# A ring of five stacks, projections a step ahead, weight loads spread over the sublayers, and the band mask of every other head added on VectorE

**Profile.** How to read it: one execution, slowest core, us unless ns; L and a number is a source line. 1 busy time by engine, 2 the same in 40 slices (tenths; PEclk the granted TensorE clock), 3 DMA queues, 4 the chain that set the end, 5 groups by cost and what they waited for, 6 DMA issues and landing times. The chain is left out here.

```text
span 1607.5 us, 28520 instructions
## 1 busy us (share of the span) xinstructions
PE 1297.7 (81%) x9212; PEld 1058.4 (66%) x9212; DVE 1032.0 (64%) x2837; ACT 795.2 (49%) x1946; POOL 591.6 (37%) x973
## 2 busy tenths in 40 slices
PE   1788978899499999999564788864916899779998
PEld 1677755799378888887343566643914777658887
DVE  3666745346487777778586678853335676478776
ACT  1244544110487777777351444542301454457886
POOL 5355650000254444444334010126055666632222
PEclk9998979799699999999786889986956999789999
DMA  6432300000730000000005323201113333022120
GB/s 209 54 47 44 41 2 1 1 1 1 244 98 5 4 5 4 1 2 1 0 1 136 47 46 46 41 11 42 35 35 50 51 51 44 2 54 61 52 60 14
DMA packets 63101, 66.14 MB, mean 41 GB/s; under 512 B 8219, under 2 KB 55260, under 8 KB 62316
## 3 DMA queue, kind: packets, MB, share of 16 engines
q1 hardware_dynamic: 61196, 60.71, 17.9%
q0 software_dynamic: 1760, 3.61, 1.0%
HBM read 31.42 MB, written 12.58 MB: 27 GB/s over the span
## 5 line engine op out<-in xcount | busy, mean ns | idle before, releaser
L2700 POOL TENSOR_SCALAR L_pn<-L_pn,L_rs 128x256 f32<-128x256 f32 x128 | 138.6, 1083 | 191.8 <-DVE L_rs L2722 189.1
L565 DVE TENSOR_REDUCE L_mx<-bank 128x2 f32<-128x384 f32 x256 | 138.9, 552 | 84.4 <-PE bank L322 83.1
L444 ACT ACTIVATE L_pt<-bank 128x384 f32<-128x384 f32 x256 | 124.7, 492 | 131.2 <-PE bank L333 123.4
L507 POOL TENSOR_SCALAR_AFFINE_SELECT L_pt<-L_pt 128x254 f32<-128x254 f32 x256 | 105.1, 411 | 133.7 <-ACT L_pt L444 132.2
L322 PE MATMUL bank<-L_k_stack,L_q_stack 128*128 128x192 f32 x512 | 138.4, 357 | 0.0
L2656 ACT ACTIVATE L_pn<-bank,L_nm 128x256 f32<-128x256 f32 x256 | 119.4, 474 | 23.3 <-DVE L_nm L2745 23.3
L312 PE MATMUL bank<-window_mask,identb 128*128 128x384 bf16 x256 | 92.0, 359 | 48.1 <-DMA L_k_stack<-L_parts 22.4
L2124 DVE TENSOR_TENSOR F_hl<-F_hs,F_hh 128x512 fp32r<-128x512 f32 x128 | 102.1, 823 | 36.1 <-ACT F_hh L2061 35.8
L333 PE MATMUL bank<-L_q_stack,L_k_stack 128*128 128x192 f32 x512 | 106.1, 294 | 6.0 <-DMA L_q_stack<-L_sh 5.6
L1084 DVE TENSOR_REDUCE L_mx<-bank 128x2 f32<-128x512 f32 x128 | 85.5, 681 | 35.2 <-PE bank L799 34.6
L513 POOL TENSOR_SCALAR_AFFINE_SELECT L_pt<-L_pt 128x254 f32<-128x254 f32 x256 | 105.0, 411 | 0.0
(11 more groups left out here) (453 smaller groups left out, 3657.9 us busy)
## 6 DMA issues: line engine op xcount, KB each, us to landing
L_q_stack<-L_parts SPq DMA_DIRECT2D x144, 64.0 KB
L_k_stack<-L_parts SPq DMA_DIRECT2D x144, 64.0 KB
expert_rows<-clear_row SPq DMA_DIRECT2D x8, 1024.0 KB, 10.5
F_gb<-gate_rows SPq DMA_DIRECT2D x32, 256.0 KB, 4.1
L_ct<-in_ctxT SPq DMA_DIRECT2D x32, 128.0 KB, 3.3
place_early<-in_F_W SPq DMA_DIRECT2D x2, 2048.0 KB, 10.7
place_middle<-in_F_W SPq DMA_DIRECT2D x2, 2048.0 KB, 14.1
place_early<-in_F_W SPq DMA_DIRECT2D x1, 1536.0 KB
```

The source lines that it names most:

```text
L444: act.activation(pt[:, n % PR, :, :], src, ACT.Exp, scale=scale).then_inc(p_ready, 1)
L507: g.affine_select(out=far, in_=far, compare_op=ALU.is_ge, fill=0.0, base=-1, pattern=[[WINDOW, TPB], [-1, P - 1]], channel_multiplier=1).t ...
L565: v.tensor_reduce(mx[:, u % 2, h, :], NPS[n % 2][:, 0:TPB * W].rearrange("p (t n) -> p t n", t=TPB), AX.X, ALU.max).then_inc(max_ready, 1)
L2700: g.tensor_scalar(pn[:, n % 4, 0, :], pn[:, n % 4, 0, :], rs[:, n % 4, 0:1], None, ALU.mult).then_inc(norm0_ready, 1)
```

**Old kernel.**

- time, median of 3 runs: 1613.3 us (1612.61 to 1616.3)
- profiled execution: 1609.27 us, its span in the trace 1607.5 us
- mean granted TensorE clock: 0.895 of full speed
- busy share of the span: TensorE 81%, VectorE 64%, ScalarE 49%, GpSimd 37%
- first and last mask matmul of the two banded layers: 44.4 us and 1372.6 us
- roped attention, its largest groups: between about 840 and 1080 us
- bytes moved by DMA: 66.14 MB, mean 41 GB/s

**Reference program.**

```python
q, k, v = heads(query @ Wq.T + bq), heads(key @ Wk.T + bk), heads(value @ Wv.T + bv)
scores = einsum('bhqd,bhkd->bhqk', q, k) / sqrt(8)
local = abs(idx[:, None] - idx[None, :]) <= 64
scores = where(local, scores, -inf)
ctx = einsum('bhqk,bhkd->bhqd', softmax(scores), v)          # layer 2: no band, rotary keys
x = x + tanh(g) * (ctx @ Wo.T + bo)                           # then a layer norm and the feed-forward
```

**Change tried.** RING goes from 4 to 5 in the banded and roped attentions. The parts of q and k get two buffers, the projection and its split are made one step earlier, and each slot of the ring has its own semaphore. In each step SyncE now issues the shift rows of the last step first, then the stack of two steps ahead, then up to two loads of weights for a later sublayer. Weight loads are no longer all issued at the start: each sublayer's large matrices are cut into chunks and issued during an earlier sublayer, in a place in SBUF that is free by then. In the banded layers the odd heads lose their mask matmul; for them VectorE replaces one reduction over 2 x 192 columns by two instructions that add the mask and reduce. The clearing of the spent semaphores moves behind GpSimd's memsets, and two slots of k are cleared in the first step. The roped attention has the same edits but those of the mask.

```diff
-RING = 4
+RING = 5
...
-def banded_attention(c, L, w, gate):
+def banded_attention(c, L, w, gate, next_loads):
...
-    stack_loads = lambda u: 16 * (7 * (u // 2 + 1) - min(u // 2 + 1, RING // 2))
+    stack_loads = lambda u: 16 * sum(7 if n >= RING else 6 for n in range(u % RING, u + 1, RING))
...
-        parts = sb("parts", [P, 4, S], F32R)
+        parts = sb("parts", [P, 2, 4, S], F32R)
...
+        banded_scores = sb("banded_scores", [P, TPB, W], BF16)
         batch = lambda b: slice(TPB * b, TPB * (b + 1))
+        masked_by_max = lambda h: h % 2 == 1
...
-                            src = parts[hf * 64:hf * 64 + 64, part, :].bitcast(F32)
+                            src = parts[hf * 64:hf * 64 + 64, b % 2, part, :].bitcast(F32)
                             sp.dma_start(dst[DH * term:DH * (term + 1), r, :, :].bitcast(F32),
-                                         src).then_inc(stacked[u % 2], 16)
+                                         src).then_inc(stacked[u % RING], 16)
...
                 for t in range(U + 2):
                     if t % 2 == 0 and t // 2 + 2 < B:
                         load_ctx(t // 2 + 2)
-                    if t >= 1 and t + 1 < U:
-                        stack(t + 1)
                     if t >= 1 and t - 1 < U:
                         shift(t - 1)
+                    if t + 2 < U:
+                        stack(t + 2)
+                    for s, dst, src in next_loads[2 * t:2 * t + 2]:
+                        sp.dma_start(dst, src).then_inc(s, 16)
...
                     need(pe, split_q, 4 * b)
-                    need(pe, sh_ready, 4 * (b - 1))
+                    need(pe, sh_ready, 4 * b - 6)
...
                     need(pe, max_ready, n - 1)
                     if h == 0:
-                        pe.wait_ge(stacked[u % 2], stack_loads(u))
-                    put_mask(NPS[n % 2])
+                        pe.wait_ge(stacked[u % RING], stack_loads(u))
+                    masked = not masked_by_max(h)
+                    if masked:
+                        put_mask(NPS[n % 2])
                     for t in range(TPB):
                         m = pe.matmul(NPS[n % 2][:, t * W:(t + 1) * W], QS[:, r, h, t * P:(t + 1) * P],
-                                      KS[:, r, h, lo[t]:lo[t] + W], start=False, stop=True,
+                                      KS[:, r, h, lo[t]:lo[t] + W], start=not masked, stop=True,
                                       skip_group_check=True)
                     m.then_inc(n_ready, 1)
...
                     pe.wait_ge(max_ready, (u + 1) * HU)
                     need(pe, sh_ready, 2 * u)
-                    if u % 2 == 0:
-                        pe.wait_ge(split_q, 4 * min(B, u // 2 + 2))
-                    else:
+                    if u == 0:
+                        pe.wait_ge(split_q, 8)
+                    elif u % 2 == 1:
+                        pe.wait_ge(split_q, 4 * min(B, (u + 3) // 2 + 1))
                         pe.wait_ge(va_ready, min(B, (u + 1) // 2 + 1))
...
                 project_qk(0)
                 project_v(0)
+                project_qk(1)
...
-                            if even and t // 2 + 1 < B:
-                                project_qk(t // 2 + 1)
+                            if not even and (t + 3) // 2 < B:
+                                project_qk((t + 3) // 2)
...
                 def split_q_high(b):
                     act.wait_ge(proj_q, b + 1)
-                    if b >= 1:
-                        act.wait_ge(stacked[0], stack_loads(2 * b - 2))
-                        act.wait_ge(stacked[1], stack_loads(2 * b - 1))
-                    act.activation(parts[:, 0, :], PAB[:, 0:S], ACT.Identity, bias=w["bq"]).then_inc(split_q, 1)
+                    if b >= 2:
+                        for u in (2 * b - 4, 2 * b - 3):
+                            act.wait_ge(stacked[u % RING], stack_loads(u))
+                    act.activation(parts[:, b % 2, 0, :], PAB[:, 0:S], ACT.Identity, bias=w["bq"]).then_inc(split_q, 1)
...
-                split_q_high(0)
-                split_k_high(0)
+                for b in range(2):
+                    split_q_high(b)
+                    split_k_high(b)
...
-                        if h == 5 and even and t // 2 + 1 < B:
-                            split_q_high(t // 2 + 1)
-                        if h == 6 and even and t // 2 + 1 < B:
-                            split_k_high(t // 2 + 1)
+                        if h == 5 and not even and (t + 3) // 2 < B:
+                            split_q_high((t + 3) // 2)
+                        if h == 6 and not even and (t + 3) // 2 < B:
+                            split_k_high((t + 3) // 2)
...
+                g.memset(QS[:, 0].bitcast(F32), 0.0).then_inc(q_cleared, 1)
+                g.memset(QS[:, 1].bitcast(F32), 0.0).then_inc(q_cleared, 1)
+                g.memset(va[:], 1.0).then_inc(zeroed, 1)
+                for r in range(2, RING):
+                    g.memset(QS[:, r].bitcast(F32), 0.0).then_inc(q_cleared, 1)
                 c.clear_spent(g)
-
-                g.memset(QS[:, 0].bitcast(F32), 0.0).then_inc(q_cleared, 1)
-                g.memset(va[:], 1.0).then_inc(zeroed, 1)
-                for r in range(1, RING):
...
                     v.wait_ge(n_ready, n + 1)
                     if h == 0:
                         need(v, shT_ready, u - 1)
-                    v.tensor_reduce(mx[:, u % 2, h, :], NPS[n % 2][:, 0:TPB * W].rearrange("p (t n) -> p t n", t=TPB),
-                                    AX.X, ALU.max).then_inc(max_ready, 1)
+                    if masked_by_max(h):
+                        need(v, max_ready, n - 1)
+                        for t in range(TPB):
+                            i = v.tensor_tensor_reduce(banded_scores[:, t, :], NPS[n % 2][:, t * W:(t + 1) * W],
+                                                       w["mask"][:, t, :], 1.0, NEG, ALU.add, ALU.max,
+                                                       mx[:, u % 2, h, t:t + 1])
+                    else:
+                        i = v.tensor_reduce(mx[:, u % 2, h, :],
+                                            NPS[n % 2][:, 0:TPB * W].rearrange("p (t n) -> p t n", t=TPB), AX.X, ALU.max)
+                    i.then_inc(max_ready, 1)
...
                 split_low(0)
+                v.memset(KS[:, 1].bitcast(F32), 1.0).then_inc(k_cleared, 1)
                 place_v(0)
-                for r in range(1, RING):
-                    v.memset(KS[:, r].bitcast(F32), 1.0).then_inc(k_cleared, 1)
+                split_low(1)
...
+                        if t == 0 and h in (3, 6):
+                            v.memset(KS[:, 2 + h // 3].bitcast(F32), 1.0).then_inc(k_cleared, 1)
...
-                        if h == 6 and even and t // 2 + 1 < B:
-                            split_low(t // 2 + 1)
+                        if h == 7 and not even and (t + 3) // 2 < B:
+                            split_low((t + 3) // 2)
...
-                    if t == 0:
-                        for s, dst, src in next_loads:
-                            sp.dma_start(dst, src).then_inc(s, 16)
-                    if t >= 1 and t + 1 < U:
-                        stack(t + 1)
                     if t >= 1 and t - 1 < U:
                         shift(t - 1)
+                    if t + 2 < U:
+                        stack(t + 2)
+                    for s, dst, src in next_loads[2 * t:2 * t + 2]:
...
+            @block.sync
+            def _(sp):
+                for s, dst, src in next_loads:
+                    sp.dma_start(dst, src).then_inc(s, 16)
...
-        at_start, after_experts0, after_ternary = [], [], []
+        at_start, in_band0, in_experts0, in_wide, in_roped, in_band3 = [], [], [], [], [], []
...
-            def load(self, key, shape, src, place=None, when=at_start):
+                self.name, self.sem, self.count, self.when = name, c.sem(name + "_loaded"), 0, when
+
+            def load(self, key, shape, src, place=None, chunks=1):
                 self[key] = c.sb(f"{self.name}_{key}", shape, F32)[:] if place is None else place
-                self.count += 16
-                when.append((self.sem, self[key], src))
+                if chunks == 1:
+                    self.when.append((self.sem, self[key], src))
+                else:
+                    size = src.shape[1] // chunks
+                    for k in range(chunks):
+                        part = slice(k * size, (k + 1) * size)
+                        self.when.append((self.sem, self[key][:, part], src[:, part]))
+                self.count += 16 * chunks
                 self["loaded"] = [(self.sem, self.count)]
...
-        experts0 = Weights("experts0")
+        experts0 = Weights("experts0", in_band0)
+        experts0.load("W1", None, a["F0_W1"], first[:, 0:n], 3)
+        experts0.load("W2", None, a["F0_W2"], first[:, n:n + E * FT0 * D], 6)
...
-        att1 = Weights("att1")
+        att1 = Weights("att1", in_experts0)
...
```

(95 more changed lines are left out.)

92 lines of the change are left out of this document (47 added, 45 removed).

**Forecast.** TensorE was taken to carry the path in the banded layers, its longer waits ended by DMAs. Savings of 14 + 20 + 8 + 10 = 52 us, rounded up to 55 for spread loads, gave 1558 us, range 1525 to 1592.

**After the run.** The kernel now needs 3.6% less time.

The changed kernel takes 1553.33 us (median of 4 runs, 1550.96 to 1563.05) against 1613.4 us before (median of 4 runs beside it): ratio 0.9636 (95% interval 0.9592 to 0.968), 60 us less. The prediction said 1558 us, 1525 to 1592.

A forecast was written before the change was run, and what follows sets the result against it.

The forecast's parts named there:

- the start: Kernel start: only the first attention's weights go ahead of the context, giving back 14 of its 15.7 us wait.
- stacks that arrive on time in the two banded attention layers: Banded layers: stacks issued two steps ahead save 20 us of the 26 left after each layer's first stack.
- the roped attention: Roped layer: spreading out the 4 MB loaded in one burst saves 8 of the 14.7 us stack wait.
- the mask: Banded layers: 128 of 256 mask matmuls go, 20 us at most; half counted as VectorE pays, 10 us.
- spreading the loads: Whole kernel: a few more us from the wider spread of loads, raising the sum from 52 to 55 us.
- The price on VectorE: Odd heads, banded layers: two instructions of 0.4 us each replace a 551 ns reduction, 0.25 us more per head.
- The other side: Banded layers: adding reduction costs 1 us, VectorE paces steps, kernel about 1710 us; slower by over 0.2% given 0.07.

**Why the prediction was right, and which of its terms were not.**

The time was forecast at 1558 us and measured at 1553.3 us, from 1613.4 us. The forecast was a sum: 14 us at the start, 20 from stacks that arrive on time in the two banded attention layers, 8 in the roped attention, 10 from the mask, and 3 more from spreading the loads. Measured were 12.3, about 38, 6.4, about 1 and nothing (every other sublayer stayed within 0.4 us). The direction and the place of the gain were foreseen; that the sum came so close is luck, since a term that was much too small and one that was much too large nearly cancelled.

**The main cause.** 40 of the 60 us are gained in the 16 steps of each of the two banded attention layers, whose sum fell from 312.9 to 272.9 us, because the DMAs that build the stack of q and k now arrive before TensorE needs them: in these steps TensorE waited 25.8 us for stacks before and no longer does. It took two moves. Making the projection a step ahead, with two buffers for its parts, took away SyncE's wait for the split parts (15.8 us in the first layer, 1.2 us after); with that and the spread loads, but in the old ring and order and with all masks on TensorE, the steps took 292.3 us, 20.6 us less. The fifth slot together with the new order, shift rows first and then the stack of two steps ahead, took away SyncE's wait for a free slot (31.9 us before, none after); with the mask part kept, undoing both made the steps 288.9 instead of 272.9 us and the kernel 1570.4 us, so they are worth 16 us. The 3.4 us between 292.3 and 288.9 are the mask part in the old schedule. The earlier projection was not undone by itself: its share is what stays when the rest is undone; the spread loads, which stay there too, did not help the first layer but cost it 2.7 us.

**Slot and order are worth something only together.** With the slot taken away and the new order kept the kernel took 1602.7 us; with the order taken back and the slot kept 1620.1 us; with both back 1570.4 us. SyncE's queue goes in order: a stack that waits for its slot or for its parts holds up the shift rows behind it (the negated row maxima that the transposed scores need), which are needed sooner. In the kernel with the slot taken away its queue stood from 85.8 to 92.0 us at one such stack, and TensorE's transposed scores waited 27.2 us for shift rows over the span; with the order taken back they waited 45.2 us, and 6.4 us with the whole change.

**The stacks were forecast at 20 us in the banded layers, and were worth 37 to 39.** This is the step that was mis-sized. The two moves together are 20.6 + 16 us; the change with all masks back on TensorE gives 312.9 - 274.1 = 38.8 us. The prediction took TensorE's named waits for the stacks (41.5 us), left out the first of each layer and counted 20 of the 26 us that remained. As idle time that was about right. With stacks on time and all masks still on TensorE, the first layer's steps fell from 158.2 to 136.9 us and the last layer's from 154.7 to 137.2: TensorE's idle time fell by 21.9 us in the two, and its busy time by 16.9 us for the same work, while its granted clock rose from 0.92 in both to 1.00 and 0.97 of 2.4 GHz. These 16.9 us had no term in the forecast: the stretch that it read (160 to 200 us) had a clock of 1.00, where the steps as a whole had 0.92. The same shows the other way round in the kernel with the stack issued ahead of the shift rows, where TensorE was busy 26.5 us longer for the same instructions at 0.88 and 0.85. So in these steps a wait went with two losses, the idle time itself and, beside it, time at the lower clock level (1.2 GHz). How the one sets the other is not shown: in the profiled execution of the whole change the last layer had a mean of only 0.91, as it began at the lower level, and its steps were 16.7 us shorter all the same.

**The mask was forecast at 10 us and brought about 1.** With the mask back on TensorE for all heads the kernel took 1554.4 us and the banded steps 274.1 instead of 272.9 us; at like clocks, in the first layer, the mask part brought 2.0 us. The mask part alone in the kernel before took 1607.1 us, ratio 0.9984 (0.9961 to 1.0007). The price on VectorE was forecast well: 0.4 us per instruction, measured 0.349 us and 0.082 us for reading its accumulator, 0.31 us more per odd head. The Trainium skill, "VectorE: DVE Perf Modes", section "Two Vector instructions with no wait between them", says that an operation that also writes out its accumulator is two instructions; the trace agrees, with the 82 ns row beside the 349 ns one. The gain was misjudged twice. A mask matmul was put at 0.16 us; in the first layer 64 fewer made TensorE 7.1 us less busy, 0.11 us each. And half of the gain was to be kept, but 5.1 of the 7.1 us turned into idle time: by name, TensorE waited 3.4 us more for VectorE (1.6 for the row maxima, the rest for its other results) and 1.3 us more for shift rows. VectorE, busy 111.7 of 134.9 us, is by now nearly as full as TensorE at 122.2. Alone in the kernel before, the mask part met another loss: the granted clock fell from 0.92 to 0.89 in both layers. Whether having fewer matmuls to do made it fall is not shown.

**The start was forecast at 14 us and gave 12.3, for another reason than the one given.** The prediction said that the context was queued behind megabytes of weights. With 2.4 MB of weights put ahead of the context again, the first projection began at 19.05 us, as with the whole change (19.04 us), since these 16 DMAs were issued by 15.2 us, before the start block ended. In the kernel before, 37 loads beyond the first attention's own stood in the queue, issued from 7.4 to 27.8 us at about half a microsecond each; the context was issued at 28.22 us and waited for until 31.30 us. What cost time was SyncE's issuing, not the bytes: from the context's issue to its use it was 3.1 us before and 2.5 us after. The Trainium skill, "DMA: Bandwidth & Descriptors", section "Issuing engines are not separate DMA queues", calls the time to initiate a DMA usually small beside the DMA itself; for one DMA this trace agrees (0.4 us of issue, 3.1 us to its use), but 37 of them in a row put 20 us ahead of one that was waited for.

**The roped attention was forecast at 8 us and gave 6.4.** Its stacks are waited for 11.7 us less (14.7 to 3.0 us), but the scores now wait 13.5 us more for VectorE's row maxima (5.2 to 18.7 us). Its steps fell from 180.8 to 173.4 us, and stayed at 172.6 to 174.9 us in every variant that kept the earlier projection and the spread loads, with or without the fifth slot and the new order. So neither of those two pays there; whether the earlier projection or the spread loads do was not taken apart. The size is uncertain: with the mask part alone, whose roped attention is that of the kernel before, the steps took 178.0 us, and with the experts' weights loaded first the whole sublayer took 252.6 us, as long as before the change (252.7), where the changed kernel took 246.3.

**The other side.** The prediction named a reduction of 1 us or more as the way to a slower kernel; it cost 0.43 us. The way that really led there, an in-order queue held by one waiting DMA, was not among its rivals: with the stack issued ahead of the shift rows the kernel took 1620.1 us, ratio 1.0047 (1.0022 to 1.0072).

**What to carry to other kernels.**

Look at what the DMA-issuing engine waits for, not only at the waits of the compute engine: an in-order queue gains from issuing a transfer earlier only if nothing it waits for (a slot, a split) stands ahead of a transfer that is needed sooner. Deepen the ring and reorder the issues as one change; one half of it can lose more than the whole gains (here 32 or 50 us against 16). Read the granted clock over the whole stage, not in its best stretch, before you price a wait. When work is moved off the fullest engine, see first whether the engine that gets it is nearly as full.

**What the runs showed beside that.**

The weights' chunks were no burden worth naming in the first layer: the DMA share in its steps rose from 0.32 to 0.47, and taking the chunks out shortened them by 2.7 us.

The end of the roped attention, from its last row maximum to the next sublayer's first matmul, took 55.2 us in the changed kernel and 60.0 us in the one with the experts' weights loaded first, though the work there is the same. The granted clock differed: 1.00 and 1.00 in the first two stretches of about 10 us in the one, 0.84 and 0.75 in the other. Over the seven kernels with the changed roped attention or a variant of it the sublayer took 245.7 to 246.3 us in three executions and 252.5 to 252.6 us in four. Whole times of variants that are some 6 us apart are therefore better compared by the stretch that the change acts on.
